# The selective scan of a four-layer network: products kept in PSUM, first copies on ScalarE, B and C in pairs, a re-ordered batch turn

## The chip, the cores and the metric

One Trainium2 chip, all 8 NeuronCores. Each core runs the whole program on its own; the metric is the device time of the slowest core, in microseconds. A core has five engines with queues of their own, which only semaphores tie together: PE (TensorE, matrix products), DVE (VectorE), ACT (ScalarE), POOL (GpSimd) and SP (SyncE, here for DMA).

## The reference

Twelve blocks follow each other on a residual stream of 8 x 512 tokens, 128 wide. The change touches one of them, the selective scan of the first layer, which every core computes for all 8 batches:

```python
zxbcdt = u @ W_in.T                       # z0, x0, xBC, dt
xBC = silu(causal_conv4(xBC) + conv_b)    # 288 channels: x 256, B 16, C 16
dt  = softplus(dt + dt_bias); A = -exp(A_log)
def step(h, inp):                         # over 512 tokens
    x_t, B_t, C_t, dt_t = inp
    dA = exp(dt_t * A)
    h = dA * h + dt_t * x_t * B_t
    y_t = einsum('bhpn,bn->bhp', h, C_t) + D * x_t
mlp_skip = silu(z0) * x0                  # y is normed, gated, concatenated, projected
```

## The kernel before

The scan (`mamba_scan`) runs its 8 batches one after the other, each in 4 chunks of 128 tokens. There is no planner: every engine's order is the order of the code, and semaphores do the rest. `one(b, u, scan, proj)` writes, for each engine, batch b's scan interleaved with batch b+1's projections and convolution (proj). A call with b = -1 is the **opening**: norm, transposes, dt for all tokens, running sums, and batch 0's projections.

Within a chunk c of batch b:

- PE: `chunk_front` of the next chunk (transposes of x and B and the product B'C into bank 2 or 3), `chunk_differences` of the next chunk (differences of running sums into banks 0 and 1), `chunk_turn` (the last chunk's y turned back), then `chunk_back`: the carried y (L1934), the state's sum (L1935), and 8 products of the decay matrix with x (L1942, called **intra** here), then some of the next batch's projections (L1890).
- ACT: `chunk_inputs` (copy of x and B, L2061), `chunk_decay` (the exponential of the differences into `Eb`, L2068, which lies in tensor XN), and the first convolution taps `first_tap`: for one of the two x halves all four taps are made on ACT (L2026, L2031), and POOL adds them (`later_tap`); the other half and B/C get their later taps on DVE (`other_tap`, L2224).
- DVE: `finish` (y into Y), `advance` (state H, and t1, the carried part of y), `skip` (D x added, L2272), `triangle` (B'C times a triangle of ones, L2236, from PSUM into `bct` in SBUF), `mix` (decay times triangle, L2246), taps.
- POOL: `weigh` (x times two weights, L2111 and L2112) and `fade` (state times decay).

The chain through a chunk is: `finish` waits for `chunk_turn`, intra waits for `finish` and `mix`, `skip` waits for intra, `chunk_turn` waits for `skip`. Between the fourth chunk of a batch and the first of the next lies the **turn**: DVE's statistics (`measure`), ACT's SiLUs (`small_inputs`, `wide_input`, `gates`), the next batch's first `chunk_front`, its last projections (items 5 and 6), and `gated`.

Of the kernel before, what the change touches and what calls it, by code (L numbers as in the profile page):

```python
# [6 lines left out]
ALU = mybir.AluOpType  # L7
# [6 lines left out]
P = 128  # L14
# [1707 lines left out]
def mamba_scan(env):  # L1722
# [4 lines left out]
    with ExitStack() as ctx:  # L1727
# [3 lines left out]
        bct = sb("bct", [P, 2, P])  # L1731
# [6 lines left out]
        sel32 = spare[:, 2 * MH * P:3 * MH * P]  # L1738
# [24 lines left out]
        triangled = sem("triangled")  # L1763
# [26 lines left out]
        ITEMS = [("bc", 0, 48), ("xs", 0, P), ("xs", 1, P), ("z0", 0, P), ("z0", 1, P), ("x0", 0, P), ("x0", 1, P)]  # L1790
# [6 lines left out]
        TAPPED = [((0, 1), (0, 2), (0, 3)), ((1, 1), (1, 2)), ((1, 3),), ()]  # L1797

        EARLY_ROWS = {3: 2, 4: 3, 6: 4}

        def bank_of(b, k):
            if b == 0:
                return banks[(6, 7, 5, 4, 6, 7, 6)[k]]
            return banks[6 + (7 * (b % 2) + k) % 2]
# [9 lines left out]
        @block.sync  # L1814
        def _(sp):

            sp.wait_ge(x_turned, 6)
            sp.dma_start(sel32[:, :], env["s_in"]).then_inc(slanded, 16)

        @block.tensor  # L1820
        def _(pe):
            def turned_rows():
# [6 lines left out]

                for g in range(G):  # L1830
# [8 lines left out]
                    if g == FIRST_ROWS - 1:  # L1839
                        pe.wait_ge(x_copied, 1)  # L1840
                        for k in PROJECTED[0]:
                            project(0, 0, k)
# [10 lines left out]
            def cumulative_sums():  # L1853

                pe.wait_ge(steps, 8)
# [4 lines left out]
            def turn_sums():  # L1860

                pe.wait_ge(steps, 14)
                pe.wait_ge(cs_cleared, 1)
                for q in range(4):
                    for c in range(8):
                        mm = pe.transpose(banks[2 + q].bitcast(BF16)[0:96, c * P:(c + 1) * P], cs[:, q * 8 + c, :], idb[:, :])
                    mm.then_inc(cum_turned, 1)

            def sums_copied():
                pe.wait_ge(prep, 2)  # L1870
                pe.wait_ge(cum_copied, 1)
                pe.wait_ge(cum_cleared, 1)

            RATES = [turned_rows, cumulative_sums, turn_sums, sums_copied]

            def project(b, v, k):
# [8 lines left out]
                elif k < 4:  # L1885
                    pe.wait_ge(p1_dve, b * 4 - 1 + k)
                else:
                    pe.wait_ge(p1_act, b * 5 + k - 1)
                a = WL[name][0] + m * P
                pe.matmul(bank_of(b, k)[0:rows, :], env["W"][:, a:a + rows], XT[:, bass.ds(b * N, N)],  # L1890
                          start=True, stop=True).then_inc(p1_full, 1)

            def chunk_front(b, u, c):
# [7 lines left out]
                if ci == 0:  # L1901
# [50 lines left out]
            def one(b, u, scan, proj):  # L1952
# [15 lines left out]
                if proj:  # L1968
                    chunk_front(b + 1, v, 0)
# [8 lines left out]
        def _(act):  # L1978
            act.sem_inc(decay, 1)

            def rates():
                root(act, env, sd[:, :], ve[:, :], small, root_ready)
                act.activation(ea[:, :], w("alog"), ACT.Exp).then_inc(act_done, 1)
                for g in range(G):
# [8 lines left out]
                    if g == 6:  # L1993
                        wide_input(0, 0)
                gates(0)
                wide_input(0, 1)
                act.wait_ge(steps, 3)
                act.activation(ry, rt, ACT.Exp).then_inc(act_done, 1)
                act.wait_ge(steps, 4)
                act.activation(rln, ru, ACT.Ln).then_inc(act_done, 1)  # L2000

            def decays():
                act.wait_ge(cum_sums, 2)
                act.activation(flat(ecum[:, :, :]), banks[1][:, 0:NT * MH], ACT.Exp).then_inc(act_done, 1)
                act.activation(flat(etot[:, :, :]), banks[4][:, 0:NT * MH], ACT.Exp).then_inc(act_done, 1)
                act.wait_ge(steps, 10)
# [9 lines left out]
            def first_tap(b, v, k):  # L2016

                rows = ITEMS[k][2]
                act.wait_ge(p1_full, b * 7 + k + 1)
                i = (k - 1) % 3  # L2020
# [6 lines left out]
                if k < 2:  # L2027
# [5 lines left out]

            def small_inputs(n):
                act.wait_ge(taps, n * 6 + 3)
                act.activation(BT[:, n % 2, :], acc[0:16, 2, :], ACT.Silu).then_inc(conv_ready, 1)
                act.activation(CT[:, n % 2, :], acc[32:48, 2, :], ACT.Silu).then_inc(conv_ready, 1)

            def wide_input(n, m):
                if m == 0:  # L2040
                    act.wait_ge(taps, n * 6 + 6)
                else:
                    act.wait_ge(pool_taps, n * 3 + 3)
# [26 lines left out]
            def one(b, u, scan, proj):  # L2070
                v = 1 - u
                n = b + 1
                for c in range(TPG):
# [10 lines left out]
                if proj:  # L2084
                    if scan:
# [6 lines left out]
                    chunk_inputs(n * 4)  # L2092

# [4 lines left out]
        def _(pool):  # L2098
# [21 lines left out]
            def later_tap(n, j):  # L2120
                pool.wait_ge(p1_act, n * 5 + 3)
                if j > 1:
                    pool.wait_ge(pool_taps, n * 3 + j - 1)
                pool.tensor_tensor(acc[:, 1, j:N], acc[:, 1, j:N], shifted[j - 1][:, 0:N - j], ALU.add).then_inc(pool_taps, 1)

            def rates():

                pool.wait_ge(small, 5)
# [6 lines left out]
            def one(b, u, scan, proj):  # L2135
                if not scan:
                    rates()
                for c in range(TPG):
# [3 lines left out]
                    if proj:  # L2142
                        for j in ((), (1,), (2, 3), ())[c]:
# [10 lines left out]
        def _(dve):  # L2154
# [11 lines left out]
            def rates():  # L2166
# [6 lines left out]
                for k, j in TAPPED[0] + TAPPED[1] + TAPPED[2]:  # L2173
                    other_tap(0, 0, k, j)

                dve.wait_ge(raw, 1)
                step(dve.tensor_tensor(rx, banks[0][:, 0:NT * MH].rearrange("p (t h) -> p t h", h=MH),
                                       w("dtb").unsqueeze(1).to_broadcast(sh), ALU.add))
                step(dve.tensor_scalar(ra, rx, -1.0, None, ALU.mult))
                step(dve.tensor_tensor(rt, rx, ra, ALU.min))  # L2180
                dve.wait_ge(act_done, 2)
                step(dve.tensor_scalar(ru, ry, 1.0, None, ALU.add))
                step(dve.tensor_scalar(ra, ru, -1.0, None, ALU.add))
                step(dve.tensor_tensor(ra, ry, ra, ALU.subtract))
                dve.wait_ge(act_done, 3)
                dve.tensor_tensor(ra, ra, rln, ALU.add).then_inc(logged, 1)
                dve.wait_ge(logged, 1)
                step(dve.scalar_tensor_tensor(dt[:, :, :], rx, 0.0, ra, ALU.max, ALU.add))
                dve.wait_ge(act_done, 1)
                step(dve.scalar_tensor_tensor(ra, dt[:, :, :], -1.0, ea[:, :].unsqueeze(1).to_broadcast(sh), ALU.mult, ALU.mult))  # L2190

            def select_rows():
                dve.wait_ge(slanded, 16)
# [383 lines left out]
```

## Time and profile before

| what | value |
|---|---|
| median of 3 runs | 808.56 us (808.52 to 897.15) |
| profiled execution | 809.34 us; span of its slowest core 807.6 us |
| spans of the 8 cores | 801.3 to 807.6 us |
| PE busy | 630.4 us (78%) |
| DVE busy | 536.7 us (66%) |
| ACT busy | 355.0 us (44%) |
| POOL busy | 222.3 us (28%) |

The shares of the span mix twelve blocks with different limits. The scan lies between about 96 and 313 us of the span; only this stretch is changed. In a timeline row the first number is the start, the second the length, and brackets hold the idle time before it and what ended it; matmuls follow each other in a pipeline, so the distance between starts, not the length, is what one costs. A product of f32 tensors is shown as two records.

### The profile page before, as it was taken

What the parts mean: (1) busy time and instruction counts of PE and PEld (TensorE: products, weight loads), DVE (VectorE), ACT (ScalarE), POOL (GpSimd) and SP (SyncE); (2) the same over time, 40 slices, a digit from 0 to 9 for tenths busy, and PEclk for the clock granted to TensorE, in tenths of its full rate; (3) what the DMA queues carried; (4) which work ended last, traced back from release to release, by engine and by line L of the source; (5) the groups of instructions that cost most, each with busy time, mean ns of one, the idle gap of its engine ahead of it and who ended that gap; (6) DMA issues with size and microseconds to landing.
All of it is one profiled execution on the core that took longest, in us unless ns stands there. A gap on an engine that the chain in (4) does not pass through costs nothing. (4 is left out here: it accounts for less than half of the span.)

```text
span 807.6 us, 10749 instructions; the slowest of 8 cores (801.3 to 807.6 us)
## 1 busy us (share of the span) xinstructions
PE 630.4 (78%) x3551; PEld 376.2 (47%) x3585; DVE 536.7 (66%) x1478; ACT 355.0 (44%) x590; POOL 222.3 (28%) x289
## 2 busy tenths in 40 slices
PE   0899696999999996999797877998495525578975
PEld 0786364444444443777686453222253302343433
DVE  4566857788887887452686668881676767557623
ACT  1354473667666663433354332366222243132451
POOL 0300152554544562534752151000011303200000
PEclk9999887999999996999899796699697656577998
DMA  9200000000000000000300001100000000002000
GB/s 254 75 1 1 0 27 1 2 1 1 1 2 1 1 1 2 1 1 1 104 1 0 2 1 38 32 1 1 1 0 1 0 0 0 0 9 62 2 1 14
DMA packets 5727, 13.06 MB, mean 16 GB/s; under 512 B 1352, under 2 KB 4264, under 8 KB 5288
## 3 DMA queue, kind: packets, MB, share of 16 engines
q1 hardware_dynamic: 5240, 9.38, 3.8%
q10 hardware_dynamic: 432, 2.99, 1.4%
q8 instruction: 29, 0.48, 0.2%
q14 instruction: 26, 0.21, 0.1%
HBM read 9.25 MB, written 0.26 MB: 12 GB/s over the span
## 5 line engine op out<-in xcount | busy, mean ns | idle before, releaser
L1623 DVE TENSOR_REDUCE a_mx<-PS 128x1 f32<-128x512 f32 (+3 forms) x128 | 67.8, 583 | 21.0 <-PE PS L1453 12.7
L1563 ACT ACTIVATE a_Pb<-PS 128x1024 f32<-128x1024 f32 (+3 forms) x64 | 52.8, 866 | 58.7 <-PE PS L1488 29.9
L1890 PE MATMUL PS<-XT,W 128*128 128x512 f32 (+1 forms) x112 | 63.8, 682 | 0.0
L458 ACT ACTIVATE r_gates<-PS,W 128x256 f32<-128x256 f32 x96 | 40.9, 473 | 47.1 <-PE PS L415 45.0
L409 PE MATMUL PS<-XT,W 128*128 128x256 f32 x192 | 49.6, 397 | 1.7 <-DMA own_slot<-own 1.7
L415 PE MATMUL PS<-r_c,W 128*128 128x256 f32 x192 | 48.0, 387 | 0.0
L1451 PE MATMUL PS<-Ks,Qs 128*128 128x512 bf16 (+3 forms) x120 | 42.8, 401 | 6.2 <-DVE a_mx L1623 3.7
L2246 DVE SCALAR_TENSOR_TENSOR XN<-XN,ms_bct 128x1024 f32<-128x1024 f32 x32 | 41.2, 1289 | 3.6
L409 PEld LDWEIGHTS PS<-XT,W 128*128 128x128 f32 x192 | 37.9, 199 | 7.7 <-DMA own_slot<-own 2.1
L2068 ACT ACTIVATE XN<-PS 128x1024 f32<-128x1024 f32 x32 | 32.9, 1029 | 17.8 <-PE PS L1921 17.7
L415 PEld LDWEIGHTS PS<-r_c,W 128*128 128x128 f32 x192 | 36.8, 197 | 4.9
L319 DVE SCALAR_TENSOR_TENSOR X<-PS,X 128x512 f32<-128x512 f32 x16 | 11.0, 689 | 41.9 <-PE PS L304 38.4
L2111 POOL TENSOR_TENSOR ms_xw<-ms_xt,mb_ws 128x256 f32<-128x256 f32 x32 | 21.3, 665 | 62.7 <-ACT ms_xt L2061 62.7
L1486 PE MATMUL PS<-Qs,Ks 128*128 128x512 bf16 (+3 forms) x123 | 34.0, 352 | 5.4 <-DMA Qs<-a_mT 3.5
L526 DVE TENSOR_TENSOR r_tmp<-r_gates,r_c 128x256 f32<-128x256 f32 x32 | 17.6, 551 | 29.3 <-ACT r_gates L458 28.8
L2224 DVE SCALAR_TENSOR_TENSOR ms_acc<-PS,W,ms_acc 48x511 f32<-48x511 f32 (+5 forms) x48 | 35.6, 741 | 1.4 <-ACT ms_acc L2026 0.4
L289 PE MATMUL PS<-W,own_XN 128*128 128x128 f32 x28 | 9.4, 467 | 32.0 <-DVE own_XN L261 27.3
L396 PE MATMUL PS<-W,XN 128*128 128x128 f32 x64 | 11.1, 311 | 26.7 <-DVE XN L367 26.7
L1451 PEld LDWEIGHTS PS<-Ks,Qs 128*128 128x128 bf16 x128 | 12.5, 103 | 41.4 <-DVE a_mx L1623 31.6
L2426 POOL TENSOR_TENSOR mo_gy<-mo_gt,mo_nT 128x512 f32<-128x512 f32 x16 | 20.3, 1270 | 38.8 <-ACT mo_gt L2408 38.8
L2461 PE MATMUL PS<-mo_nT,W 128*128 128x512 f32 x64 | 30.7, 626 | 0.1
L1502 PE MATMUL PS<-a_Pb,Va 128*32 128x512 f32 (+3 forms) x256 | 29.0, 525 | 0.4 <-ACT a_Pb L1563 0.4
(405 smaller groups left out, 1552.6 us busy)
## 6 DMA issues: line engine op xcount, KB each, us to landing
W<-w ACTq DMA_DIRECT2D x1, 1900.0 KB, 17.7
W<-w SPq DMA_DIRECT2D x1, 1900.0 KB, 21.5
WE<-e SPq DMA_DIRECT2D x1, 1536.0 KB, 9.5
X<-x SPq DMA_DIRECT2D x2, 512.0 KB, 8.7
X<-x ACTq DMA_DIRECT2D x2, 512.0 KB, 9.0
Qs<-a_qparts SPq DMA_DIRECT2D x12, 80.0 KB
Ks<-a_kparts SPq DMA_DIRECT2D x12, 80.0 KB
r_w_raw<-q SPq DMA_DIRECT2D x1, 560.0 KB, 7.8
```

What stands on the lines that cost most here:

```text
L409: pe.matmul(banks[3 * h_ + k][:, 0:HALF], w(wx), rows, start=True, stop=False)
L415: pe.matmul(banks[3 * h_ + k][:, 0:HALF], w(u), c[:, h_, :], start=False, stop=True).then_inc(sums_ready, 1)
L458: act.activation(gates[:, h_, k, :], banks[3 * h_ + k][:, 0:HALF], fn, bias=w(b)).then_inc(gate_ready, 1)
L1451: mm = pe.matmul(bank[:, 0:cols], Qs[:, h, qt * P:(qt + 1) * P], Ks[:, h, 0:cols], start=True, stop=not causal)
L1486: mm = pe.matmul(bank[:, q0:N], Ks[:, h, kt * P:(kt + 1) * P], Qs[:, h, q0:N], start=True, stop=not causal)
L1563: act.activation(Pb[:, kt % 2, 2 * pair:2 * pair + 2, q0:N], PS[:, 2 * pair:2 * pair + 2, q0:N], ACT.Exp).then_inc(exped, 1)
L1623: take(kind, n, lambda bank: dve.tensor_reduce(mx[:, g % 2, qt * JH + j:qt * JH + j + 1], bank[:, 0:cols], AX_X, ALU.max))
L1890: pe.matmul(bank_of(b, k)[0:rows, :], env["W"][:, a:a + rows], XT[:, bass.ds(b * N, N)], start=True, stop=True).then_inc(p1_full, 1)
L2068: act.activation(Eb[:, ci % 2, :, :].rearrange("p (q h) t -> p q (h t)", q=2), PS[:, 0:2, :], ACT.Exp).then_inc(decay, 1)
L2224: dve.scalar_tensor_tensor(acc[0:rows, i, j:N], bank[0:rows, 0:N - j], w("convw", rows)[:, i * DCONV + 3 - j:i * DCONV + 4 - j], acc[0:row ...
L2246: dve.scalar_tensor_tensor(Eb[:, p, :, :], Eb[:, p, :, :], 1.0, bct[:, p, :].unsqueeze(1).to_broadcast([P, MH, P]), ALU.min, ALU.mult).the ...
L2461: mm = pe.matmul(banks[2 + m], env["W"][:, a:a + P], nT[:, u, k, :], start=(k == 0), stop=(k == 1))
```

## The change

- `triangle` writes its result back into the PSUM bank it read, and `mix` reads it there; `bct` is gone.
- The first chunk's copies of H and of y go from DVE (L2264, L2284) to ACT (`first_state`, `first_y`).
- B and C are projected for two batches at once: batches 0, 2, 4, 6 issue two products of 64 rows into one bank (rows 0 to 47 this batch, 64 to 111 the next), and taps run over 128 rows with weights from `cwbc`; batches 1, 3, 5, 7 project, tap and add nothing for B and C.
- The x half that POOL adds is now the first one (`SPREAD = 1`, banks and `TAPPED` follow): ACT makes its four taps in the first chunk, DVE taps the other half.
- In the fourth chunk DVE's `finish` stands ahead of the tap. At the turn `gated` stands ahead of `mix`.
- The next batch's first exponential moves from ahead of the SiLUs to behind them.
- Opening: 12 products with the identity on PE while it waits for the norm; softplus in two instructions fewer; the selection rows cast earlier; running sums read straight behind the first sum product; their transposes split in two halves, with the first differences between.

```diff
+        SPREAD = 1
-        TAPPED = [((0, 1), (0, 2), (0, 3)), ((1, 1), (1, 2)), ((1, 3),), ()]
+        TAPPED = [((0, 1), (0, 2), (0, 3)), ((2, 1), (2, 2)), (), ((2, 3),)]
+                for _ in range(AWAITING_NORM):
+                    pe.matmul(banks[5][:, 0:P], w("ident"), w("ident"), start=True, stop=True)
...
+                if k == 0 and b % 2:
+                    pe.sem_inc(p1_full, 1)
+                    return
...
+                if k == 0:
+                    pe.matmul(bank_of(b, k)[64:64 + rows, :], env["W"][:, a:a + rows], XT[:, bass.ds((b + 1) * N, N)],
+                              start=True, stop=True)
...
+            def first_state(b):
+                act.wait_ge(s_sums, b * 4 + 1)
+                act.activation(H[:, :], banks[5][0:16, 0:DI], ACT.Copy).then_inc(state, 1)
+
+            def first_y(b):
+                act.wait_ge(y_sums, b * 4 + 1)
+                act.activation(Y[:, b * 4, :], banks[4][:, DI:2 * DI], ACT.Copy).then_inc(y_used, 1)
...
                     if scan and c < TPG - 1:
                         chunk_inputs(ci)
-                    if scan and c < TPG - 1 or proj and c == TPG - 1:
+                    if scan and c == 1:
+                        first_y(b)
+                    if scan and c < TPG - 1:
                         chunk_decay(ci)
+                    if scan and c == 0:
+                        first_state(b)
...
                     chunk_inputs(n * 4)
+                    if scan:
+                        chunk_decay(n * 4)
...
-                        for j in ((), (1,), (2, 3), ())[c]:
+                        for j in ((), (1, 2), (3,), ())[c]:
...
-                dve.tensor_tensor(bct[:, p, :], banks[2 + p][:, DI + 16:DI + 16 + P], w("tri"), ALU.mult).then_inc(triangled, 1)
+                bc = banks[2 + p][:, DI + 16:DI + 16 + P]
+                dve.tensor_tensor(bc, bc, w("tri"), ALU.mult).then_inc(triangled, 1)
...
                     if scan and last >= 0:
                         finish(last)
+                    if proj and scan and c == TPG - 1:
+                        for k, j in TAPPED[c]:
+                            other_tap(b + 1, v, k, j)
...
                 if proj:
                     n = b + 1
-                    if not scan:
-                        gated(n)
+                    gated(n)
                     mix(n, 0)
-                    if scan:
-                        gated(n)
```

**DVE, from the third to the fourth chunk.** ms_yT is written by `skip`, mb_Y by `finish`, ms_t and ms_H by `advance`, ms_acc by a tap; tile XN is the decay matrix that `mix` rewrites. Before:

```order
L2272 SCALAR_TENSOR_TENSOR ms_yT<-ms_xc,W,PS 128x128 x2
L2236 TENSOR_TENSOR ms_bct<-PS,W 128x128
L2246 SCALAR_TENSOR_TENSOR XN<-XN,ms_bct 128x1024
L2224 SCALAR_TENSOR_TENSOR ms_acc<-PS,W,ms_acc 128x509
L2282 TENSOR_TENSOR mb_Y<-PS,ms_t 128x256
L2260 TENSOR_TENSOR ms_t<-PS,mb_ecum 128x256
```

and with the change:

```order
L2331 SCALAR_TENSOR_TENSOR ms_yT<-ms_xc,W,PS 128x128 x2
L2297 TENSOR_TENSOR PS<-PS,W 128x128
L2307 SCALAR_TENSOR_TENSOR XN<-XN,PS 128x1024
L2341 TENSOR_TENSOR mb_Y<-PS,ms_t 128x256
L2285 SCALAR_TENSOR_TENSOR ms_acc<-PS,W,ms_acc 128x509
L2321 TENSOR_TENSOR ms_t<-PS,mb_ecum 128x256
```

The tap (ms_acc) has moved behind `finish`, and the triangle's product stays in PS.

**ACT, the turn of a batch.** ms_xt is `chunk_inputs`, XN 128x1024 the exponential, ms_BT, ms_CT, ms_xc and XN 128x512 the SiLUs. Before:

```order
L2061 ACTIVATE ms_xt<-PS 128x272
L2068 ACTIVATE XN<-PS 128x1024 x2
L2036 ACT_TABLE_LOAD
L2036 ACTIVATE ms_BT<-ms_acc 16x512
L2037 ACTIVATE ms_CT<-ms_acc 16x512
L2044 ACTIVATE ms_xc<-ms_acc 128x512 x2
L2052 ACTIVATE XN<-PS 128x512 x2
L2061 ACTIVATE ms_xt<-PS 128x272 x2
L2068 ACT_TABLE_LOAD
L2068 ACTIVATE XN<-PS 128x1024
```

and with the change:

```order
L2107 ACTIVATE ms_xt<-PS 128x272
L2114 ACTIVATE XN<-PS 128x1024
L2082 ACT_TABLE_LOAD
L2082 ACTIVATE ms_BT<-ms_acc 16x512
L2083 ACTIVATE ms_CT<-ms_acc 16x512
L2090 ACTIVATE ms_xc<-ms_acc 128x512 x2
L2098 ACTIVATE XN<-PS 128x512 x2
L2107 ACTIVATE ms_xt<-PS 128x272
L2114 ACT_TABLE_LOAD
L2114 ACTIVATE XN<-PS 128x1024
L2107 ACTIVATE ms_xt<-PS 128x272
L2114 ACTIVATE XN<-PS 128x1024
```

One of the two exponentials ahead of the first table load now stands behind the second, and behind the first of the two copies.

**ACT, first to second chunk, a batch that projects B and C.** ms_H and mb_Y are the copies taken from DVE; ms_acc, XN 128x512 and ms_shifted are first taps. Before:

```order
L2061 ACTIVATE ms_xt<-PS 128x272 x2
L2068 ACT_TABLE_LOAD
L2068 ACTIVATE XN<-PS 128x1024
L2026 ACTIVATE ms_acc<-PS,W 48x512
L2026 ACTIVATE ms_acc<-PS,W 128x512
L2061 ACTIVATE ms_xt<-PS 128x272
L2068 ACTIVATE XN<-PS 128x1024
```

and with the change:

```order
L2114 ACTIVATE XN<-PS 128x1024
L2073 ACTIVATE ms_H<-PS 16x256
L2053 ACTIVATE ms_acc<-PS,ms_cwbc 128x512
L2063 ACTIVATE ms_acc<-PS,W 128x512
L2068 ACTIVATE XN<-PS,W 128x512 x2
L2068 ACTIVATE ms_shifted<-PS,W 128x512
L2107 ACTIVATE ms_xt<-PS 128x272
L2077 ACTIVATE mb_Y<-PS 128x256
L2114 ACTIVATE XN<-PS 128x1024
```

Between the first chunk's exponential and the second's, ACT has three more taps and two copies.

## Rows read from the trace of the kernel before

**Rows 1.** Timeline, PE, one batch: start us, us, engine, line, tensors, [idle before].

```profile
229.02 0.65 PE L1942 MATMUL PS<-XN,ms_xdt 128*32 128x128 f32 x16 [0.40 <-DVE mb_Y L2282]
...
234.71 0.64 PE L1942 MATMUL PS<-XN,ms_xdt 128*32 128x128 f32 x16
...
239.44 0.65 PE L1942 MATMUL PS<-XN,ms_xdt 128*32 128x128 f32 x16
...
243.88 0.64 PE L1942 MATMUL PS<-XN,ms_xdt 128*32 128x128 f32 x16 [1.15 <-DVE mb_Y L2282]
```

**Rows 2.** Windows: length; busy us of PE, PEld, DVE, ACT, POOL; PEclk, DMA.

```profile
183.00:206.00 23.00, 21.35 (x161) 10.75 (x162) 19.98 (x44) 15.88 (x23) 12.35 (x15) 1.00 0.01 1
...
228.90:251.80 22.90, 21.17 (x149) 10.64 (x152) 18.51 (x42) 14.57 (x22) 10.66 (x12) 0.93 0.00 1
```

**Rows 3.** Timeline, PE, 290 to 299 us, the turn to the last batch.

```profile
290.61 0.64 PE L1942 MATMUL PS<-XN,ms_xdt 128*32 128x128 f32 x16 [1.15 <-DVE mb_Y L2282]
291.19 1.99 PE L1890 MATMUL PS<-XT,W 128*128 128x512 f32 x4
293.01 0.38 PE L1908 MATMUL PS<-W,ms_xc 128*128 128x128 f32 x2
...
293.80 1.99 PE L1890 MATMUL PS<-XT,W 128*128 128x512 f32 x4
...
298.26 0.64 PE L1942 MATMUL PS<-XN,ms_xdt 128*32 128x128 f32 x16
```

**Rows 4.** Timeline, DVE, 289 to 297 us, the same turn.

```profile
289.19 0.73 DVE L2224 SCALAR_TENSOR_TENSOR ms_acc<-PS,W,ms_acc 128x509 f32<-128x509 f32 x1
290.13 0.42 DVE L2282 TENSOR_TENSOR mb_Y<-PS,ms_t 128x256 f32<-128x256 f32 x1 [0.21 <-DVE ms_acc L2224]
...
291.33 0.60 DVE L2272 SCALAR_TENSOR_TENSOR ms_yT<-ms_xc,W,PS 128x128 f32<-128x128 f32 x2
291.85 1.40 DVE L2290 BATCH_NORM_STATS2 ms_st<-mb_Y 128x6 f32<-128x256 f32 x4
...
296.88 0.69 DVE L2300 TENSOR_TENSOR mb_mlp<-XN,PS 128x512 f32<-128x512 f32 x1 [0.21 <-DVE mb_mlp L2300]
```

**Rows 5.** Timeline, ACT, second chunk of one batch, 213 to 216 us.

```profile
213.57 0.78 ACT L2026 ACTIVATE ms_acc<-PS,W 128x512 f32<-128x512 f32 x1 [1.94 <-PE PS L1890]
...
215.96 0.41 ACT L2061 ACTIVATE ms_xt<-PS 128x272 f32<-128x272 f32 x1
```

**Rows 6.** Timeline, ACT, 288 to 294 us, the turn of rows 3.

```profile
288.09 1.02 ACT L2068 ACTIVATE XN<-PS 128x1024 f32<-128x1024 f32 x1 [1.20 <-PE PS L1921]
289.13 1.28 ACT L2036 ACT_TABLE_LOAD   x1
290.42 0.63 ACT L2036 ACTIVATE ms_BT<-ms_acc 16x512 f32<-16x512 f32 x1
...
293.90 0.40 ACT L2061 ACTIVATE ms_xt<-PS 128x272 f32<-128x272 f32 x1
```

**Rows 7.** Groups, 140 to 312 us: xcount, busy us, mean ns, idle before.

```profile
L2224 DVE SCALAR_TENSOR_TENSOR ms_acc<-PS,W,ms_acc 48x511 f32<-48x511 f32 x7 | 5.1, 735 | 0.0
```

**Rows 8.** Timeline, PE, start of the scan's opening.

```profile
98.63 1.96 PE L1837 MATMUL PS<-W,XN 128*128 128x128 f32 x8 [6.17 <-DVE XN L1807]
100.52 3.95 PE L1890 MATMUL PS<-XT,W 128*48 128x512 f32 x4
```

**Rows 9.** Timeline, DVE, end of the opening and first chunk.

```profile
125.53 0.42 DVE L2201 COPY mb_Y<-PS 128x256 f32<-128x256 f32 x1 [1.53 <-ACT mb_etot L2005]
...
134.62 1.34 DVE L2246 SCALAR_TENSOR_TENSOR XN<-XN,ms_bct 128x1024 f32<-128x1024 f32 x1
...
137.62 0.61 DVE L2272 SCALAR_TENSOR_TENSOR ms_yT<-ms_xc,W,PS 128x128 f32<-128x128 f32 x2
```

**Rows 10.** Line L2112 on POOL: duration ns min/median/max, first and last start.

```profile
L2112 POOL TENSOR_TENSOR ms_xdt<-ms_xt,mb_dt x32: 608/615/1596, 134.8 to 305.6; 128x256 f32<-128x256 f32 x32
```

**Rows 11.** Line L2246 on DVE, the same view.

```profile
L2246 DVE SCALAR_TENSOR_TENSOR XN<-XN,ms_bct x32: 1224/1226/1461, 134.6 to 307.6; 128x1024 f32<-128x1024 f32 x32
```

More of the change, by code:

```diff
@@ L1860, in turn_sums, with turn_part @@
             def turn_sums():
-                pe.wait_ge(steps, 14)
+                pe.wait_ge(steps, 12)
                 pe.wait_ge(cs_cleared, 1)
[L1864 to L1867, printed above, removed]
+                turn_part(0)
+                turn_part(1)
+            def turn_part(q):
+                for c in range(8):
+                    mm = pe.transpose(banks[2 + q].bitcast(BF16)[0:96, c * P:(c + 1) * P], cs[:, q * 8 + c, :], idb[:, :])
+                mm.then_inc(cum_turned, 1)
             def sums_copied():
@@ L1968, in one @@
                 if proj:
+                    if not scan:
+                        turn_rest()
                     chunk_front(b + 1, v, 0)
@@ L2016, in first_tap @@
             def first_tap(b, v, k):
-                rows = ITEMS[k][2]
                 act.wait_ge(p1_full, b * 7 + k + 1)
+                if k == 0:
+                    if b % 2:
+                        act.sem_inc(p1_act, 1)
+                    else:
+                        if b:
+                            act.wait_ge(conv_ready, b * 4)
+                        act.wait_ge(cw_copied, 4)
+                        act.activation(acc[:, 2, :], bank_of(b, 0), ACT.Identity, bias=cwbc[:, DCONV:DCONV + 1],
+                                       scale=cwbc[:, 3:4]).then_inc(p1_act, 1)
+                    return
+                rows = P
                 i = (k - 1) % 3
@@ L2084, in one @@
                 if proj:
+                    if not scan:
+                        chunk_decay(0)
                     if scan:
@@ L2215, in other_tap @@
             def other_tap(b, v, k, j):
-                rows = ITEMS[k][2]
+                rows = P
                 i = (k - 1) % 3
@@ L2222, in other_tap @@
                 else:
-                    dve.wait_ge(taps, b * 6 + 3 * k + j - 1)
-                dve.scalar_tensor_tensor(acc[0:rows, i, j:N], bank[0:rows, 0:N - j],
-                                         w("convw", rows)[:, i * DCONV + 3 - j:i * DCONV + 4 - j],
+                    dve.wait_ge(taps, b * 6 + 3 * (k // 2) + j - 1)
+                if k == 0 and b % 2:
+                    dve.sem_inc(taps, 1)
+                    if j == DCONV - 1:
+                        dve.sem_inc(p1_dve, 1)
+                    return
+                if k == 0:
+                    dve.wait_ge(cw_copied, 4)
+                weight = cwbc[:, 3 - j:4 - j] if k == 0 else w("convw", rows)[:, i * DCONV + 3 - j:i * DCONV + 4 - j]
+                dve.scalar_tensor_tensor(acc[0:rows, i, j:N], bank[0:rows, 0:N - j], weight,
                                          acc[0:rows, i, j:N], ALU.mult, ALU.add).then_inc(taps, 1)
                 if j == DCONV - 1:
-                    dve.wait_ge(taps, b * 6 + 3 * k + 3)
+                    dve.wait_ge(taps, b * 6 + 3 * (k // 2) + 3)
                     dve.sem_inc(p1_dve, 1)
@@ L2319, in one @@
                         measure(max(b * 4 - 1, 0), TPG if b else TPG - 1)
-                    if proj and scan:
+                    if proj and scan and c < TPG - 1:
                         for k, j in TAPPED[c]:
```

109 lines of the change are left out of this document (59 added, 50 removed).

## The prediction

> **What bounds the kernel now.** I read the page for the shares, then the windows of single batches, then the timelines of PE, DVE and ACT side by side through one batch. In an undisturbed batch PE is busy for 21.35 of 23.00 us, DVE for 19.98, ACT for 15.88 [rows 2]: the reader is to see two engines near full, so that work taken from one alone is worth little. The intra products mark the chunks. From one to the next it takes 5.69, 4.73 and 4.44 us [rows 1], and from the fourth over the turn to the next batch's first 298.26 - 290.61 = 7.65 us [rows 3], 22.51 in all. Which engine fills each piece decides what an edit is worth there:
>
> - Chunk 1 to 2 and 2 to 3: no idle time stands before the second and third intra on PE [rows 1]. PE-bound, DVE close behind.
> - Chunk 3 to 4: PE waits 1.15 us for DVE's y, mb_Y [rows 1]. DVE-bound: the tap, 0.73 us and 0.21 us until it is written, stands just ahead of that y [rows 4].
> - Turn: intra starts at 290.61, two projections follow at 291.19, the transposes at 293.01, two more projections at 293.80, and the next intra comes without a wait [rows 3]. PE-bound.
>
> In some batches TensorE runs part of the time at the lower of its two levels, 1.2 instead of 2.4 GHz: mean granted clock 0.93 over one of them [rows 2], so about 22.90 x 0.07 = 1.6 us. By the same windows it happens once more in this core's scan, both times from about the fourth intra on, behind the 1.15 us of waiting.
>
> **The change, part by part.** One projection costs PE half of 293.01 - 291.19, 0.91 us [rows 3].
>
> *Chunk 1 to 2.* The batches now fall into two kinds by the batch that is projected. When that is odd (four times) B and C cost nothing: PE saves 0.91, DVE three taps of 0.735 us [rows 7], 5.69 - 0.91 = 4.78. When it is even (three times; batch 0's lie in the opening), PE has one projection more: 5.69 + 0.91 = 6.60. The risk is ACT, which now makes the four taps of the first x half here, 2.39 us from start to the next copy (215.96 - 213.57, [rows 5]), and behind them the copy of x and the new y copy, which intra 2 awaits. Odd: projection done 0.58 + 0.91 = 1.5 after intra 1 begins (0.58 is 291.19 - 290.61 [rows 3]), taps to 4.0, x and y copies of 0.4 each to 4.75: just in time for 4.8. Even: projections done at 3.3, so 3.4 + 2.39 + 0.75 = 6.55: just in time for 6.6. DVE's own copies (H, y) go at no gain of their own here: H's copy filled time in which DVE waits for intra anyway.
>
> *Chunk 2 to 3.* PE-bound, unchanged at 4.73; DVE does one tap pair as before.
>
> *Chunk 3 to 4.* The tap leaves the path to intra 4: 4.44 - 0.94 = 3.5; the floor is PE's own 4.44 - 1.15 = 3.29. I take 3.35, as the `mix` there was also one of the long ones. The tap now delays `advance` and `skip`, which come 1.66 instead of 0.72 us after the intra (0.72 is 291.33 - 290.61 [rows 3, 4]).
>
> *Triangle in PSUM.* One and the same product takes POOL 0.61 us, or 1.59 when it starts beside `mix` [rows 10]; and `mix` takes 1.23 us, or up to 1.46 when it comes second [rows 11]. Both read SBUF twice. With one operand in PSUM that should end. What such a `mix` costs itself the trace doesn't show; the nearest row is `gated`, one operand in PSUM and half the length, 0.69 us [rows 4], so twice 0.69 less one start cost, 1.2 to 1.4 us. I take no change; bounds for 32 of them are minus 0.1 and plus 0.1 each, of which some 24 lie on the path: 2.4 us either way.
>
> *Turn.* Count from intra 4. PE's first transposes end at 293.80 - 290.61 = 3.19, its second pair of projections and the next transposes at 3.19 + 1.82 + 0.79 = 5.80. Then come the next differences, which may not overwrite the banks before the moved exponential has read them. On ACT the copy ends at 293.90 + 0.40 - 290.61 = 3.69, then come the table load of 1.28 and the exponential of 1.02 [rows 6]: 6.02 with the gaps. PE waits 0.25. DVE: `skip` at 1.66, statistics from 2.2 (1.40 us and their merging) to 4.0, first `gated` at 4.2, the second when the projection is done at 5.1, each 0.69 + 0.21 [rows 4], triangle at 6.0, a quarter as wide, so 0.4 with its wait, `mix` at 6.4 for 1.2, y at 7.6, intra 0.48 behind that (290.61 - 290.13 [rows 3, 4]): 8.07. So 8.07 instead of 7.65: the exponential behind the SiLUs and `gated` ahead of `mix` cost 0.4, since DVE formerly ran `mix` while PE still projected. The exponential of chunk 2 loses its table load in exchange, but nobody waits for it.
>
> Here a rule speaks against the change. After a load the SiLU starts 1.29 us after the load's start [rows 6]: nothing stands between. The Trainium skill, "ScalarE: Activation LUTs", section "What ACT_TABLE_LOAD costs", puts a drain of about 1.38 us on top of the 1.28. By it seven turns would each end 1.38 us later and the estimate below would be 9.7 us higher; by the row they don't, and the sum follows the row.
>
> Odd: 4.8 + 4.73 + 3.35 + 8.07 = 20.95, a gain of 1.56, four times 6.2 us. Even: 22.75, a loss of 0.24, three times 0.7. The last batch projects nothing; without the first table load and the y copy on DVE I give it 0.3.
>
> *Opening.* PE idles 6.17 us before the first transposes [rows 8], part of it before this block begins. Four records of 512 columns took 3.95 us at the low level [rows 8], so the 12 identity products, 24 records of 128 columns, take 5.9 us at most and half that at 2.4 GHz. What of it doesn't fit in the idle time pushes the first transposes back, I reckon by 2 to 3 us, and it returns about as much: the transposes and first projections, 100.52 + 3.95 - 98.63 = 5.84 us [rows 8], ran at the low level and take half at the higher. Batch 1's B and C add 0.91, and waiting for the second copy 0.6. Against it stand two softplus instructions of some 0.4 less. I put the end of the rates where it was, give or take 1.5. Behind it DVE waited 1.53 us for an exponential before it copied the sums [rows 9]; now one sum product is enough, a gain of 1.5, and one instruction of 0.42 leaves the chain. Half of the transposes now stand ahead of the first chunk's front and behind its differences, which gives back about 1.0. Net 0.95 (0 to 2). From the first `mix` to its `skip` 137.62 - 134.62 = 3.0 us [rows 9], because PE waited for POOL's long product; without that the `mix` of 1.34 and the intra of 0.58 follow each other, 1.95 with the gaps: 1.05 more. Opening: 2.0 (between a loss of 0.5 and a gain of 4).
>
> *Clock.* With PE's wait of 1.15 us nearly gone, I expect one of the two drops of the slowest core to go: 1.6 (bounds 0 and 3.2).
>
> **Sum**: 2.0 + 6.2 - 0.7 + 0.3 + 1.6 = 9.4 us against the profiled execution's 809.34, which is 0.78 above the median: 808.56 - 9.4 = 799.2. Forecast 799, its own range 795 to 803.
>
> **Rivals.**
>
> 1. *The turn eats it* (22%). If ACT's SiLUs or PE's projections come later than summed, the whole load and exponential, 1.28 + 1.02, fall on the path to `mix`. DVE's slack was the wait for the copy; the two `gated` hide 1.8 of the 2.3 only if PE has projected in time. Exposed by 1.1 more in seven turns: 799.2 + 7.7 = 807. For it: DVE, ACT and PE meet there within 0.3 us. Against: each was timed from rows. Of the 22, 3 stand for a switch of tables that costs more at this place than the 1.29 us of [rows 6]; that is the drain that the Trainium skill states on the page named above.
> 2. *PE sets the pace alone* (12%). The turn stays 7.65, chunk 3 to 4 falls to 3.29: odd 20.45, even 22.27, so 4 x 2.06 + 3 x 0.24 = 9.0; with 4 in the opening, 0.3, and both drops gone (3.2) 16.5: 792. Against it: `mix` still needs the late exponential.
> 3. *`mix` pays for PSUM* (4%), the other side. If the broadcast operand streams slower from PSUM, three of four `mix` per batch are on the path. It decides from 9.4 / 24 = 0.4 us each; at twice the length, 1.23 more, 24 x 1.23 = 29.5 less 9.4: 829. Against: `gated` reads PSUM at 0.69 us for 512 columns.
> 4. *The port stays shared* (part of the forecast's 62%): POOL's products remain at 1.59 beside `mix`. Then the opening's 1.05 goes, and 0.2 in each batch: 802.
>
> **Numbers.** Forecast and rival 4 together 62%, rival 1 22%, rival 2 12%, rival 3 4%. The range of 791 to 807 holds the forecast, rival 2's centre and rival 1 up to its price, about 8 in 10 with the tails. A measurement of this kernel tells 2%, 16 us, from no change: under 792.4 lie half of rival 2 and a tail of the forecast, 9%; over 824.7 most of rival 3, 3%; 88% between.
>
> **What would show it.** Period of odd batches 21 us and of even ones 22.7, told apart by whether B/C are projected; PE's wait before intra 4 under 0.5 us; intra 4 to the next intra about 8.1, with DVE's triangle waiting for nothing and `mix` right behind the exponential; POOL's x products all near 0.61; `mix` near 1.23 throughout; the opening's first `skip` near 135.6. I am wrong if the turn grows past 8.6, if PE waits for the y copy on ACT in the first chunk by more than 0.3, or if the low level shows more often in the scan than before.

## The result and the profile after

The changed kernel takes 797.67 us (median of 4 runs, 796.12 to 799.36) where the kernel before took 808.54 in the same comparison: a ratio of 0.9863, 95% interval 0.9846 to 0.9879. Its profiled execution took 798.24 us, the span of its slowest core 796.5. In experiments 5 to 12 many executions, those of the kernel before too (medians of 826 to 832 us), ran in a slower state, with a lower granted clock on the cores of one die or both, so 5 to 11 are read from the pieces of their scans, which repeat on all eight cores, and not from their times.

The page, busy time by engine. DVE has lost 19 us. PE's 4 more are not to be read: the page of before has 3551 records of products for 3585 of weight loads, this one 3609 for 3609, so some seem to be missing there:

```profile
PE 634.6 (80%) x3609; PEld 380.8 (48%) x3609; DVE 517.3 (65%) x1448; ACT 357.8 (45%) x602; POOL 207.0 (26%) x293
```

The pieces between intra starts (now L1967, before [rows 1]), timeline of PE, a batch whose next batch is odd. They read 4.87, 4.69, 3.30 and 8.17 us, and agree within 0.02 us in all such batches on all eight cores:

```profile
176.92 0.64 PE L1967 MATMUL PS<-XN,ms_xdt 128*32 128x128 f32 x16 [0.28 <-DVE mb_Y L2341]
181.79 0.65 PE L1967 MATMUL PS<-XN,ms_xdt 128*32 128x128 f32 x16
186.48 0.64 PE L1967 MATMUL PS<-XN,ms_xdt 128*32 128x128 f32 x16
189.78 0.64 PE L1967 MATMUL PS<-XN,ms_xdt 128*32 128x128 f32 x16 [0.28 <-DVE mb_Y L2341]
197.96 0.64 PE L1967 MATMUL PS<-XN,ms_xdt 128*32 128x128 f32 x16 [0.28 <-DVE mb_Y L2341]
```

The first chunk of a batch whose next batch is even, PE again. The two 64-row products (L1913, the other batch's; L1915, this one's) start within 0.01 us of each other, in both of their records; these two and the third projection take 157.43 - 155.46 = 1.97 us, where two projections took 231.55 - 229.60 = 1.95 before (the batch of [rows 1]). Chunk 1 to 2 is 5.88 us:

```profile
154.88 0.64 PE L1967 MATMUL PS<-XN,ms_xdt 128*32 128x128 f32 x16 [0.28 <-DVE mb_Y L2341]
155.46 0.64 PE L1913 MATMUL PS<-XT,W 128*64 128x512 f32 x1
155.46 0.64 PE L1915 MATMUL PS<-XT,W 128*64 128x512 f32 x1
155.94 0.59 PE L1913 MATMUL PS<-XT,W 128*64 128x512 f32 x1
155.94 1.65 PE L1915 MATMUL PS<-XT,W 128*64 128x512 f32 x3
157.43 0.38 PE L1933 MATMUL PS<-W,ms_xc 128*128 128x128 f32 x2
...
160.05 0.60 PE L1960 MATMUL PS<-ms_xw,ms_xt 128*16 128x256 f32 x2
160.76 0.64 PE L1967 MATMUL PS<-XN,ms_xdt 128*32 128x128 f32 x16
```

The turn behind the fourth intra at 254.95, ACT's timeline. The load of 1.28 us stands between a copy that ends at 258.64 and an exponential that starts at 259.95:

```profile
258.24 0.40 ACT L2107 ACTIVATE ms_xt<-PS 128x272 f32<-128x272 f32 x1
258.65 1.28 ACT L2114 ACT_TABLE_LOAD   x1
259.95 1.02 ACT L2114 ACTIVATE XN<-PS 128x1024 f32<-128x1024 f32 x1
```

PE's next differences, in its timeline, wait 0.21 us for that exponential:

```profile
261.03 0.39 PE L1943 MATMUL PS<-ms_nsel,mb_cumT 128*128 128x512 bf16 x1 [0.21 <-ACT XN L2114]
```

And DVE's timeline of the same turn: two `gated` (L2357) behind PE's projections, the triangle, `mix` (L2307), which starts 6.56 us after the intra, and y:

```profile
259.29 0.69 DVE L2357 TENSOR_TENSOR mb_mlp<-XN,PS 128x512 f32<-128x512 f32 x1 [0.55 <-PE PS L1915]
260.20 0.69 DVE L2357 TENSOR_TENSOR mb_mlp<-XN,PS 128x512 f32<-128x512 f32 x1 [0.21 <-PE PS L1915]
261.10 0.30 DVE L2297 TENSOR_TENSOR PS<-PS,W 128x128 f32<-128x128 f32 x1 [0.21 <-DVE mb_mlp L2357]
261.51 1.22 DVE L2307 SCALAR_TENSOR_TENSOR XN<-XN,PS 128x1024 f32<-128x1024 f32 x1
262.65 0.42 DVE L2341 TENSOR_TENSOR mb_Y<-PS,ms_t 128x256 f32<-128x256 f32 x1
```

The view of a line, POOL's second product [rows 10] and `mix` [rows 11]: the long ones are gone.

```profile
L2166 POOL TENSOR_TENSOR ms_xdt<-ms_xt,mb_dt x32: 613/616/618, 131.3 to 290.4; 128x256 f32<-128x256 f32 x32
L2307 DVE SCALAR_TENSOR_TENSOR XN<-XN,PS x32: 1220/1222/1223, 132.5 to 293.3; 128x1024 f32<-128x1024 f32 x32
```

A window over the scan, PE of the slowest core (start:end, length, busy, granted clock, DMA). Before, the clock's column of such a window read 0.98 or 0.99 on seven of eight cores; now it reads 1.00 on all eight:

```profile
134.00:292.00 158.00, 151.83 (x1208) 1.00 0.01 1
```

**Where the 11.1 us of the two profiled executions lie.** From the first to the last intra the slowest core took 172.62 us before and 161.04 after: four periods of 22.51 became 21.03 (5.9 us), three became 22.04 (1.4), two longer pieces nearly went (a first chunk of 5.99, a fourth batch's turn of 8.01, 0.6 in all), the last batch gained 0.2, and two drops of the clock of 1.7 us each are gone (3.4). The opening, from DVE's first instruction of the block to the first intra, fell from 40.59 to 38.78 (1.8). The slowest core of the second trace also began the block 0.94 us sooner. That is 14.3; behind the last intra, where nothing was changed, it took 501.6 us against 498.4, which gives 3.2 back. The eight cores there read 496.3 to 498.4 before and 497.2 to 501.6 after.

### The profile page after: what moved, and what is told of

It reads as the page before. It is cut to its first block and busy times, and to the rows that moved or that the text cites. A ratio compares the mean times of both kernels' runs of the same rounds, so it can differ in the third digit from the quotient of the medians.

```text
span 796.5 us, 10846 instructions; the slowest of 8 cores (790.8 to 796.5 us)
## 1 busy us (share of the span) xinstructions
PE 634.6 (80%) x3609; PEld 380.8 (48%) x3609; DVE 517.3 (65%) x1448; ACT 357.8 (45%) x602; POOL 207.0 (26%) x293
## 5 line engine op out<-in xcount | busy, mean ns | idle before, releaser
L1915 PE MATMUL PS<-XT,W 128*128 128x512 f32 (+1 forms) x104 | 53.9, 627 | 0.0
L1451 PE MATMUL PS<-Ks,Qs 128*128 128x512 bf16 (+3 forms) x128 | 47.6, 421 | 5.2 <-DVE a_mx L1623 3.1
L2165 POOL TENSOR_TENSOR ms_xw<-ms_xt,mb_ws 128x256 f32<-128x256 f32 x32 | 19.7, 615 | 89.3 <-ACT ms_xt L2107 89.3
L2307 DVE SCALAR_TENSOR_TENSOR XN<-XN,PS 128x1024 f32<-128x1024 f32 x32 | 39.1, 1222 | 3.6 <-DVE PS L2297 0.2
L1486 PE MATMUL PS<-Qs,Ks 128*128 128x512 bf16 (+3 forms) x128 | 36.2, 361 | 5.9 <-DMA Qs<-a_mT 4.5
L2465 ACT ACTIVATE mo_gt<-PS,W 128x512 f32<-128x512 f32 x16 | 11.0, 688 | 40.7 <-PE PS L2518 40.7
```

What stands on the lines that cost most here:

```text
L1451: mm = pe.matmul(bank[:, 0:cols], Qs[:, h, qt * P:(qt + 1) * P], Ks[:, h, 0:cols], start=True, stop=not causal)
L1486: mm = pe.matmul(bank[:, q0:N], Ks[:, h, kt * P:(kt + 1) * P], Qs[:, h, q0:N], start=True, stop=not causal)
L2307: dve.scalar_tensor_tensor(Eb[:, p, :, :], Eb[:, p, :, :], 1.0, banks[2 + p][:, DI + 16:DI + 16 + P].unsqueeze(1).to_broadcast([P, MH, P]) ...
```

## The experiments

Each is the changed kernel with one edit, unless it says that it is the kernel before. "Drop" means a piece 1.3 to 1.7 us longer than its like, with PE's records at the lower level.

**1. The old turn.** In ACT's and DVE's code:

```diff
-                    if scan and c < TPG - 1:
+                    if scan and c < TPG - 1 or proj and scan and c == TPG - 1:
                         chunk_decay(ci)
...
                     chunk_inputs(n * 4)
-                    if scan:
-                        chunk_decay(n * 4)
...
-                    gated(n)
+                    if not scan:
+                        gated(n)
                     mix(n, 0)
+                    if scan:
+                        gated(n)
```

> The changed kernel, with its turn as before: the next batch's exponential ahead of the SiLUs, gated behind mix. Theory A (the re-ordering alone made the turn grow from 7.65 to 8.17 us, as the prediction's sum has it): the turn falls back to about 7.65, all else stays, 7 x 0.5 = 3.6 us faster than the changed kernel, near 794 us. Theory B (the short fourth chunk no longer leaves time for the exponential ahead of the SiLUs: exponential 253.3 to 254.3 in the changed kernel's time, table load to 255.6, four SiLUs to 258.1, where PE wants the x halves at 257.34): the SiLUs come about 0.8 us too late, the turn becomes 8.4 to 8.5 and the kernel 2 us slower than the changed one, near 800 us.

802.23 us, ratio 0.9906 (0.9873 to 0.9939). Chunk 3 to 4 stays 3.30, the turn takes 8.55, in two batches 8.90, and the scan 164.57 us instead of 161.04: theory B, with 3.5 us lost in the scan where 2 were summed. PE's transposes wait for the x half, as its timeline shows:

```profile
149.62 0.44 PE L1933 MATMUL PS<-W,ms_xc 128*128 128x128 f32 x2 [0.72 <-ACT ms_xc L2090]
```

**2. The tap ahead of y.** `finish(last)` and the loop over `TAPPED[c]` in the fourth chunk change places.

> The changed kernel, with the fourth chunk's tap ahead of y again. Theory A (the tap stood on the path and the wait for it went with the drops of the clock): chunk 3 to 4 grows from 3.30 to 4.24 us or a little more, seven times 0.94 = 6.6 us, and PE waits about 1.2 us again before the fourth intra; if that wait is what the low level needs, cores show drops of about 1.7 us in the scan again, up to two each: 804 to 808 us. Theory B (chunk 4 is shorter for another reason, PE's or mix's): within 1 us of the changed kernel, 798. Theory C (the drops went because of something else, such as the opening): 804 us and the granted clock stays 1.00 through the scan on all cores.

808.77 us, ratio 1.0002 (0.9984 to 1.002): the whole gain is gone. Chunk 3 to 4 takes 4.26, the turn stays 8.17, seven times 0.96 = 6.7 us: theory A. And the drops are back, up to four on a core where two were expected: 24 on the eight cores (four each on cores 1, 2, 4, 5 and 7) where the kernel before had 13. In PE's timeline of one, on core 2, the four records of two projections take 3.26 us from start to start behind the wait, at a mean granted clock of 0.55, where those of the next two take 1.82 at 1.00:

```profile
170.51 0.85 PE L1967 MATMUL PS<-XN,ms_xdt 128*32 128x128 f32 x16 [1.24 <-DVE mb_Y L2341]
171.29 3.43 PE L1915 MATMUL PS<-XT,W 128*128 128x512 f32 x4
174.55 0.38 PE L1933 MATMUL PS<-W,ms_xc 128*128 128x128 f32 x2
...
175.34 1.98 PE L1915 MATMUL PS<-XT,W 128*128 128x512 f32 x4
177.16 0.38 PE L1933 MATMUL PS<-W,ms_xc 128*128 128x128 f32 x2
```

**3. The triangle in SBUF again.**

```diff
+        bct = sb("bct", [P, 2, P])
...
-                dve.tensor_tensor(bc, bc, w("tri"), ALU.mult).then_inc(triangled, 1)
+                dve.tensor_tensor(bct[:, p, :], bc, w("tri"), ALU.mult).then_inc(triangled, 1)
```

and `mix` reads `bct`.

> The changed kernel, with the triangle's product in an SBUF tensor again (the result is written there and mix reads it there). Theory A (two SBUF operands of mix hold back POOL's products): one POOL product per batch goes from 0.61 to up to 1.6 us again, some mix take 1.3 to 1.46 instead of 1.22 us, the first mix to its skip goes from 2.07 back towards 3.0 us; in all 1 to 3 us slower, 799 to 801. Theory B (the place of the triangle matters nowhere on the path now that POOL's products start elsewhere): durations may differ, the time stays within 0.5 us of 797.7.

811.75 us, ratio 1.0031 (1.0014 to 1.0048): 14 us slower than the changed kernel, far beyond theory A's 1 to 3. Chunk 2 to 3 takes 5.65, 3 to 4 3.99, the turn 8.48: 0.96 + 0.69 + 0.31, seven times 1.96 = 13.7 us. DVE, POOL and PE in the timeline of a third chunk: `mix` and POOL's two taps start together, and both stretch, `mix` to 2.19 us where the changed kernel's takes 1.22; then PE waits 0.89 us:

```profile
163.79 2.19 DVE L2308 SCALAR_TENSOR_TENSOR XN<-XN,ms_bct 128x1024 f32<-128x1024 f32 x1
163.64 3.29 POOL L2179 TENSOR_TENSOR ms_acc<-ms_acc,XN 128x511 f32<-128x511 f32 x2
167.82 0.64 PE L1968 MATMUL PS<-XN,ms_xdt 128*32 128x128 f32 x16 [0.89 <-DVE mb_Y L2342]
```

The same two taps in the changed kernel, POOL's timeline, take 2.49 us:

```profile
162.23 2.49 POOL L2178 TENSOR_TENSOR ms_acc<-ms_acc,XN 128x511 f32<-128x511 f32 x2
```

Two more `mix` of a batch are long: 1.98 us ahead of the fourth intra, beside POOL's third tap, and 1.53 ahead of the first, beside POOL's two products, of which the second takes 1.60 again. These three, 0.97, 0.76 and 0.31 over 1.22, are about what the three pieces have grown by. So theory A's mechanism holds, but not its size: with the first x half given to POOL, its taps start beside `mix` in each batch, which they did not in the order of before. The Trainium skill, "SBUF — State Buffer", section "Who interferes with whom", says that a DVE instruction with two SBUF inputs contends with a GpSimd instruction that reads SBUF, and that the one which starts second waits. The trace agrees: the first of the two taps, which starts ahead of `mix`, keeps its 1.25 us, `mix` takes 0.97 more, and the second tap, which starts behind `mix`, 0.80 more.

**4. The second B and C product into the same rows.**

```diff
-                    pe.matmul(bank_of(b, k)[64:64 + rows, :], ...
+                    low = 0 if b else 64
+                    pe.matmul(bank_of(b, k)[low:low + rows, :], ...
```

> The changed kernel, but the second B and C product of batches 2, 4 and 6 (next batch's tokens) writes rows 0 to 47 as the first does, instead of rows 64 to 111, and is overwritten by it: the same products and columns, only the target rows differ; B and C of batches 3, 5 and 7 are left out by this. Theory A (two products of 64 rows into different halves of a bank run side by side in the array, so the second cost nothing): now they run one after the other, PE's transposes come 0.9 to 1.0 us later, and chunk 1 to 2 of even batches grows from 5.88 to 6.6 to 6.9 us, 2.1 to 3 us in all, 800 to 801. Theory B (the second product costs as much wherever it writes, and the even batches gained for another reason): chunk 1 to 2 stays 5.88, 798 us.

798.82 us, ratio 0.9863 (0.9827 to 0.9899). The kernel leaves out B and C of three batches; the amount of work is the same. Chunk 1 to 2 of even batches grows from 5.88 to 6.73 us on all cores, all else stays, and the scan takes 163.57 us instead of 161.04; of these 2.5 us the times show 1.1, in the spread of the blocks behind. PE's timeline: L1913's records now stand ahead of L1915's, and the transposes come at 158.27 instead of 157.43:

```profile
155.45 1.07 PE L1914 MATMUL PS<-XT,W 128*64 128x512 f32 x2
156.36 2.08 PE L1916 MATMUL PS<-XT,W 128*64 128x512 f32 x4
158.27 0.38 PE L1934 MATMUL PS<-W,ms_xc 128*128 128x128 f32 x2
```

Theory A: side by side the second product costs 0.02 us (1.97 - 1.95), one behind the other 0.87 (158.27 - 155.45 - 1.95). Whether the array or the rows of the bank make it wait, the run does not tell.

**5. The triangle ahead of `gated` in the turn.** `triangle(n * 4)` is called ahead of `gated(n)`, and `mix(n, 0)` leaves it out.

> The changed kernel, with the turn's triangle ahead of the two gated instead of between them and mix. Theory A (the turn is DVE's row of gated, gated, triangle, mix, y behind PE's last projection): the triangle, 0.30 us and its 0.1 us gap, falls into DVE's wait of 0.55 us ahead of the first gated, mix starts 0.4 us earlier just behind the exponential's end, and the turn shortens from 8.17 to 7.80 to 7.85 us, where PE's own chain (last state sum at 262.24 and 0.54 more) takes over: 2.3 to 2.6 us faster than the changed kernel, near 795.3. Theory B (the late exponential sets mix's start): the turn stays within 0.1 us of 8.17, 797.5.

821.44 us beside 825.84 of the kernel before on that chip, 0.9952 (0.9915 to 0.9989). The turn takes 7.87 us in five of seven batches, 8.14 and 8.12 in two; the scan 159.37 instead of 161.04. Theory A, a little short: 1.7 us in the scan where 2.3 to 2.6 were summed, and `mix` now waits for the exponential (fourth row). In one of the two longer turns the second `gated` starts 0.37 us late, after 0.58 us instead of 0.21 (last row), with PE's projection no later; in the other it is `mix`, 0.35 us late. What holds them there stays open. DVE's timeline:

```profile
193.59 0.30 DVE L2297 TENSOR_TENSOR PS<-PS,W 128x128 f32<-128x128 f32 x1
194.15 0.69 DVE L2358 TENSOR_TENSOR mb_mlp<-XN,PS 128x512 f32<-128x512 f32 x1 [0.26 <-PE PS L1915]
195.05 0.69 DVE L2358 TENSOR_TENSOR mb_mlp<-XN,PS 128x512 f32<-128x512 f32 x1 [0.21 <-PE PS L1915]
195.96 1.22 DVE L2308 SCALAR_TENSOR_TENSOR XN<-XN,PS 128x1024 f32<-128x1024 f32 x1 [0.22 <-ACT XN L2114]
...
174.42 0.69 DVE L2358 TENSOR_TENSOR mb_mlp<-XN,PS 128x512 f32<-128x512 f32 x1 [0.58 <-PE PS L1915]
```

**6. The first y copied ahead of x.** `first_y(b)` is called ahead of `chunk_inputs(ci)`.

> The changed kernel, with ACT's copy of the first chunk's y ahead of the copy of x in the second chunk, not behind it. Theory A (the second intra waits 0.17 us for that copy, in odd and in even batches): chunk 1 to 2 falls from 4.87 to 4.70 and from 5.88 to 5.71 us, DVE's wait ahead of t1 from 0.84 to 0.57, and seven or eight times 0.17 = 1.2 to 1.4 us go: 796.4. Theory B (the 0.71 us between the state sum and the second intra are PE's own): no change, 797.7.

819.46 us beside 825.84, 0.9929 (0.9909 to 0.9948). Chunk 1 to 2 falls to 4.58 and 5.59, by 0.29 and not by 0.17; chunk 2 to 3 takes 4.85 instead of 4.69 and chunk 3 to 4 3.25 instead of 3.30, so that 0.18 us a batch stays: scan 159.79, 1.25 us less. Theory A, but the intra can follow the state sum 0.42 us later (PE's timeline), sooner than the 0.54 that was taken for PE's own, and chunk 2 to 3 is now DVE's:

```profile
158.30 0.61 PE L1960 MATMUL PS<-ms_xw,ms_xt 128*16 128x256 f32 x2
158.72 0.64 PE L1967 MATMUL PS<-XN,ms_xdt 128*32 128x128 f32 x16
```

**7. No identity products.** `AWAITING_NORM = 0`.

> The changed kernel without the 12 identity products ahead of the opening's transposes. Theory A (the products only shift work: they push the first transposes back by about 2.4 us, and the transposes and first projections run twice as fast for it): the first intra comes within 0.5 us of where it comes in the changed kernel, seen from DVE's first instruction of the block; 797.7 us. Theory B (they give back more than they cost): the first transposes start 2.4 us earlier but run at the low level until after the first projections, and the first intra comes 1 us later, 798.7. Theory C (they cost more than they bring): 1 us faster, 796.7.

809.47 us beside 828.67, 0.9898 (0.9855 to 0.9941). From DVE's first instruction of the block to the first intra the median core takes 38.90 us; the changed kernel 38.54, the kernel before 40.30. Theory A's bound of 0.5 holds, and neither B nor C is seen. That the 12 products bring anything is not shown: the opening varies between cores (37.44 to 39.19 in the changed kernel), and the nine traces here of kernels with these products have medians of 38.33 to 38.85.

**8. The kernel before, with the triangle in PSUM.**

> The kernel before, with the triangle's product in PSUM and nothing else changed. Theory A (in the order of before, POOL's products and mix meet once a batch): mix ahead of the fourth chunk goes from 1.45 to 1.22 us and chunk 3 to 4 from 4.44 to 4.21, seven times 0.23 = 1.6 us, and the first mix to its skip falls from 3.0 to 2.07 us: 2.6 us faster than before, near 806. Theory B (the place of the triangle is worth as much as it costs to undo it in the changed kernel, 1.95 us a batch): 14 us faster, 795.

835.94 us beside 825.84, 1.0101 (1.0036 to 1.0165). In the scan nothing is slower: chunk 3 to 4 falls from 4.44 to 4.24, but the turn grows from 7.65 to 7.83, so that the period stays 22.50; no core has a drop, which makes the scan 168.75 us, and in the opening the first intra follows the first `mix` after 1.37 us instead of 1.98 (median cores). The longer time says nothing of the edit: the profiled execution's slowest core spent 532 us behind the last intra, in blocks that are the same in both kernels, where the cores of the kernel before spent 496 to 498. Neither theory is right: the gain of A ran into the turn, B's is far away.

**9. The kernel before, with y ahead of the tap.**

> The kernel before, with y ahead of the fourth chunk's tap and nothing else changed. Theory A (the tap's place alone brings the gain): chunk 3 to 4 falls from 4.44 to 3.5 us, the turn stays at 7.65, and the drops of the clock in the scan go: 7 x 0.94 + 3.4 = 10 us, near 798.5. Theory B (the turn gives it back, because ACT's exponential, table load and SiLUs ahead of PE's transposes don't become any earlier): chunk 3 to 4 falls to 3.5, the turn grows to 8.4 to 8.6 us, so the period stays within 0.2 us of 22.5, and only the drops, up to 3.4 us, may go: 805 to 808.5.

825.7 us beside 825.84: no difference. Chunk 3 to 4 falls to 3.48, the turn grows to 8.60, the period is 22.50 as before. The drops of the later batches are gone; five cores have one in the first batch. Theory B. PE waits in the turn for what it waited for in experiment 1, the x half on ACT:

```profile
153.63 0.44 PE L1908 MATMUL PS<-W,ms_xc 128*128 128x128 f32 x2 [0.60 <-ACT ms_xc L2044]
```

**10 to 12. Both edits of 5 and 6 together,** beside the changed kernel on one chip, and once more alone.

> The changed kernel once more, unaltered, on the same chip as the two that follow, so that they are compared with it and not only with the kernel before. Expected 797.7 us, 0.986 of the kernel before; scan from first to last intra 161.0 us.

816.11 us beside 828.67; the profiled execution took 798.88, and its scan 161.0 us, as foreseen.

> The changed kernel with both earlier edits: the turn's triangle ahead of the two gated, and ACT's copy of the first chunk's y ahead of its copy of x. Theory A (they shorten different pieces): odd period 20.86 - 0.30 = 20.56, even 21.86 - 0.30 = 21.56 or, where the second gated comes late, 21.85; scan from first to last intra 161.04 - 1.25 - 1.67 = 158.1 us and 794.7 us, 3 us faster than the changed kernel. Theory B (the 0.16 us that chunk 2 to 3 gave back in the one and PE's chain in the other leave one gain of the two): scan 159.4, 796.

817.24 us beside 828.67. The scan takes 158.15 us on all cores, odd periods 20.55, even ones 21.82, 21.81 and 21.56: theory A for the scan. The time does not show it, beside the 816.11 of the changed kernel there.

> The changed kernel with both edits (the turn's triangle ahead of the two gated, the first y copied ahead of x) once more, for its time beside the kernel before. Theory A (what the scan gained, 161.0 to 158.15 us from first to last intra, reaches the end of the program, as the blocks behind it only follow): 3 us less than the changed kernel's 797.7, 794.7, a ratio to the kernel before of 0.983. Theory B (the blocks behind give it back): 797 to 798, ratio 0.986 to 0.987.

793.57 us, ratio to the kernel before 0.9803 (0.9774 to 0.9832): theory A, and 1.1 us more. The interval lies below the changed kernel's, which comes from another comparison; by medians it is 4.1 us faster than 797.67, of which the scan explains 2.9. This version beats both.

## Why the prediction was right or wrong, point by point

The median of 797.67 us lies 1.3 below the forecast of 799. Part of that is luck: the scan and its opening gained 4 us more than summed (13.4 against 9.4), 2.1 of it in the even batches and 1.8 from the clock, and on the slowest core the blocks behind gave 3.2 back.

- **Even batches: the step that failed.** "PE has one projection more: 5.69 + 0.91 = 6.60". The term was mis-sized: the second product costs 0.02 us, since the two write different halves of a bank and run side by side; experiment 4 puts them in one half and measures 6.73. So the even batches gain 0.47 each instead of losing 0.24, 2.1 us in all. The Trainium skill, "TensorE: Matmul & The Clock Gate", section "Part 3: Packing small matmuls — row/col tiling", says that small products in different tiles of the array run concurrently, and that the output's start partition picks the column tile. The trace agrees, with two starts at 155.46.
- **Odd batches** came to 21.03 us against 20.95: 4.87 (4.8), 4.69 (4.73), 3.30 (3.35), 8.17 (8.07).
- **The y copy on ACT** was not just in time: by experiment 6 it cost 0.29 us in the first chunk, just under the 0.3 that would have counted as wrong, and 0.18 a batch in all. DVE's t1 waited for it besides, 0.84 us in even batches and 2.06 in odd ones; in experiment 6 it waits for PE's state sum instead, 0.72 and 1.94.
- **Chunk 3 to 4 and the turn** came out as summed, PE's wait for the exponential at 0.21 (0.25), `mix` 6.56 us behind the intra (6.4), y 7.70 (7.6). But the prediction priced them as a gain of 1.1 and a loss of 0.4 that could be added. They are one edit: for chunk 3 to 4 and the turn together the kernel before takes 12.09 us, y ahead of the tap alone 12.08 (experiment 9), the new turn without it 12.43 (2), y ahead with the old turn 11.85 (1), both 11.47. The first two are read on the kernel before, the other three on the changed one; the changed kernel with both edits undone was not run. With y early and the exponential ahead of the SiLUs, ACT is late for PE's transposes; with the exponential late and y late, the wait stays and the turn is longer. And "the exponential behind the SiLUs and `gated` ahead of `mix` cost 0.4" named the wrong debtor: with both put back the turn is longer, 8.55 (experiment 1), and 0.30 of its growth goes when the triangle alone is moved (experiment 5).
- **The table load** of the moved exponential took 1.30 us from its start to the exponential's, as the row of before had it. The rule cited from the Trainium skill, "ScalarE: Activation LUTs", section "What ACT_TABLE_LOAD costs", with a drain of 1.38 us more, is not borne out here: copy, load and exponential follow each other within 0.02 us. Rival 1 did not come.
- **Triangle in PSUM.** `mix` takes 1.22 us, POOL's products 0.61: PSUM costs `mix` nothing, and rival 3 is gone. "I take no change" holds in the order of before, where the period stays 22.50 (experiment 8). In the new order the triangle in PSUM is worth 14 us (experiment 3), where rival 4 priced a port that stayed shared at 3. That price was read from the order of before, in which POOL's taps run beside no `mix`; in the new order they do.
- **Opening**: from DVE's first instruction to the first intra 1.8 us are gained, to the first `skip`, as the prediction counted, 2.1 against 2.0. The rates ended 0.4 us sooner (I had said no change), the first `mix` came 1.2 sooner in all, its `skip` 134.55 - 132.48 = 2.07 us behind it (1.95 was forecast). Of this, 0.6 goes to PSUM by experiment 8; that the identity products have a share is not shown (experiment 7).

```profile
132.48 1.22 DVE L2307 SCALAR_TENSOR_TENSOR XN<-XN,PS 128x1024 f32<-128x1024 f32 x1
134.55 0.61 DVE L2331 SCALAR_TENSOR_TENSOR ms_yT<-ms_xc,W,PS 128x128 f32<-128x128 f32 x2 [0.85 <-PE PS L1967]
```

- **Clock**: the other term that was mis-sized. Both drops went, 3.4 us, where one of 1.6 was summed. That PE's wait ahead of the fourth intra brings them is supported by experiment 2 (wait 1.24 us, 24 drops), the kernel before (1.15, 13), 8 (0.93, none) and the changed kernel (0.28, none). It is not the whole of it: experiment 3 has waits of 0.89 and 0.98 in a row and no drop, 9 has 0.19 and five in its first batch, and one of the 13 of the kernel before stands in its first chunk too. What brings these six stays open.
- **Rival 2** (PE alone sets the pace) got chunk 3 to 4 and both drops right; the turn was not 7.65.

## What to carry to other kernels

A wait that is moved off one engine is worth nothing until the engine that is late next has been moved too: price an edit and the re-ordering behind it as one, by the sum of the pieces on both sides. Before pricing one more small product on PE, look at which rows of the bank it writes: into the free half it was nearly free. A shared SBUF port costs by who starts beside whom, so an edit that moves POOL's work needs its own look at what DVE reads at that time.

## What the runs showed of the hardware that was not expected

Two f32 products of 64 rows into the two halves of one bank cost about 1.0 us together (1.97 less the third projection's 0.96), and 1.8 into the same half. An intra can start 0.42 us after the state sum. With two PE waits a batch of nearly a microsecond the granted clock stayed at 1.00 through the scan (experiment 3); with one of 1.24 us it fell up to four times in eight batches (2). In some batches a DVE instruction of the turn starts some 0.35 us later than in the others, the same ones on all cores (the turn of 8.01 before, 8.90 in experiment 1, 8.14 in 5), though what it waits for is no later. In each of these the trace has a DMA packet of the kind "instruction" on queue q14 that starts 0.55 to 0.97 us behind the late instruction, so that the loading of the program may have to do with it; but each core's scan has seven such packets, most of them without a late instruction, and no run here varied it.
